# Two waits for stacked keys and queries, a reordered entry, a moved bias table and a moved shared product

## The edit

Entry of `xattn0`: Wk is loaded ahead of Wq, and `FIRST` has the four key products ahead of the four query products. Casts and low parts of the weights are made in ten pieces (`PIECES`: four of Wk, four of Wq, two of Wv) and are interleaved with the entry's other work; each product waits for its own piece. The bias table `relpad` is laid in `spread_own` and its store is issued after the loads of batch 2, and the zeroing DMAs are spread over batches 1 and 2. End of `xattn0`: the shared product `z11` is moved from the last slot to a place between the reciprocals and the `LATE` products. `xattn1`: the loads of the queries' stack are counted on a semaphore of their own (`late_in`), which PE waits for ahead of the scores of head 8, not of head 0.

```diff
-        relpad = oT_own[1][0:H1, 0:2, :].rearrange("p m s -> p (m s)")[:, 0:4 * P - 1]
+        relpad = spread_own[0:H1, 0:2, :].rearrange("p m s -> p (m s)")[:, 0:4 * P - 1]
...
-                     ("z10", 0, 6), ("z11", 0, 6), ("xf", -1, 6), ("logits", -1, 7))
+                     ("z10", 0, 6), ("xf", -1, 6), ("logits", -1, 7))
...
-        FIRST = ("ctx", "lat", "q0", "k0", "q1", "k1", "q2", "k2", "q3", "k3", "v0", "v1", "v2", "v3")
+        FIRST = ("ctx", "lat", "k0", "k1", "k2", "k3", "q0", "q1", "q2", "q3", "v0", "v1", "v2", "v3")
+        PIECES = [(1, slice(256 * i, 256 * (i + 1))) for i in range(4)] + [(0, slice(256 * i, 256 * (i + 1))) for i in range(4)] \
+            + [(2, slice(512 * i, 512 * (i + 1))) for i in range(2)]
+        BETWEEN = ("z11",)
...
-            for n, w in enumerate((Wq, Wkv[:, 0:INNER], Wkv[:, INNER:2 * INNER])):
+            for n, w in ((1, Wkv[:, 0:INNER]), (0, Wq), (2, Wkv[:, INNER:2 * INNER])):
                 sp.dma_start(w_rows[n], w.rearrange("(c p) n -> p c n", p=P)).then_inc(w_loaded[n], 16)
             sp.wait_ge(cn_ready, T)
             load(1)
             sp.dma_start(wo[:], Wo.rearrange("(j p) n -> p j n", p=P)).then_inc(wo_loaded, 16)
+            sp.wait_ge(cn_ready, T * 2)
+            load(2)
+            sp.wait_ge(tables_ready, 6)
+            sp.dma_start(scratch_rel, relpad.unsqueeze(1).to_broadcast([H1, P, 4 * P - 1])).then_inc(scratch_stored, 16)
             for w, rows in ((sw1, s1), (sw3, s3), (sw2, s2)):
                 sp.dma_start(rows, w.rearrange("(c p) n -> p c n", p=P)).then_inc(shared_loaded, 16)
-            sp.wait_ge(tables_ready, 6)
-            sp.dma_start(scratch_rel, relpad.unsqueeze(1).to_broadcast([H1, P, 4 * P - 1])).then_inc(scratch_stored, 16)
             for b in range(B):
-                if b + 2 < B:
+                if b and b + 2 < B:
                     sp.wait_ge(cn_ready, T * (b + 2))
                     load(b + 2)
                 if b >= 1:
                     spread(b - 1)
                 if b == 0:
                     sp.wait_ge(scratch_stored, 16)
-                    sp.wait_ge(consts_ready, 3)
-                    for j in range(ZERO_DMAS):
+                if b in (1, 2):
+                    if b == 1:
+                        sp.wait_ge(consts_ready, 3)
+                    for j in range((b - 1) * ZERO_DMAS // 2, b * ZERO_DMAS // 2):
...
+            def low_piece(i):                                     # DVE
+                n, at = PIECES[i]
+                dve.wait_ge(w_hi, i + 1)
+                nc.vector.tensor_tensor(w2[n][1][:, :, at], w_rows[n][:, :, at], w2[n][0][:, :, at].bitcast(F32), ALU.subtract).then_inc(w_lo, 1)
+            for step in range(4):
+                front(0, step)
+            low_piece(0)
+            take("ctx", 0)
+            low_piece(1)
+            take("lat", 0)
...
+            low_piece(2)
...
-            for n in range(3):
-                dve.wait_ge(w_hi, n + 1)
-                nc.vector.tensor_tensor(w2[n][1][:], w_rows[n], w2[n][0][:].bitcast(F32), ALU.subtract).then_inc(w_lo, 1)
+            for i in range(3, len(PIECES)):
+                low_piece(i)
...
             reciprocals(LAST)
+            for name in BETWEEN:
+                take(name, LAST)
             with_bias(LAST)
...
-                if (b, j) == (1, 0):
-                    act.wait_ge(scratch_stored, 16)
...
+            high_piece(0)                                         # ACT
+            high_piece(1)
             take("ctx", 0)
             take("lat", 0)
-            for n in range(3):
-                act.wait_ge(w_loaded[n], 16)
-                nc.scalar.copy(w2[n][0][:], w_rows[n]).then_inc(w_hi, 1)
-            for name in FIRST[2:]:
+            for i in range(2, 6):
+                high_piece(i)
+            for i, name in enumerate(FIRST[2:]):
                 take(name, 0)
+                if 6 + i < len(PIECES):
+                    high_piece(6 + i)
...
-                        pe.wait_ge(w_lo, {"q": 1, "k": 2}[name[0]])
+                        pe.wait_ge(w_lo, {"k": 1, "q": 5}[name[0]] + int(name[1]))
...
-                        pe.wait_ge(w_lo, 3)
+                        pe.wait_ge(w_lo, 9 + int(name[1]) % 2)
...
+        late_in = env["shared_loaded"]                            # xattn1
...
-                        sp.dma_start(stacked[name][p][at:at + DK, lo:M, :].bitcast(F32), rows).then_inc(stacks_in, 16)
+                        sp.dma_start(stacked[name][p][at:at + DK, lo:M, :].bitcast(F32), rows).then_inc(late_in if c0 else stacks_in, 16)
...
+                    if h + 2 == H // 2:
+                        pe.wait_ge(late_in, 48 + 128 * (b + 1))
...
-                            pe.wait_ge(stacks_in, 256 * (b + 2))
+                            pe.wait_ge(stacks_in, 128 * (b + 2))
...
-            pe.wait_ge(stacks_in, 384)
+            pe.wait_ge(stacks_in, 256)
             scores(0, 0, 0)
```

More of the change, by code:

```diff
@@ L568, in xattn0 @@
         where = {}
-        for i, use in enumerate([(n, 0) for n in FIRST] + [u for b in range(B) for j in range(PAIRS) for u in uses_at(b, j)] + [(n, LAST) for n in LATE]):
+        for i, use in enumerate([(n, 0) for n in FIRST] + [u for b in range(B) for j in range(PAIRS) for u in uses_at(b, j)] + [(n, LAST) for n in BETWEEN + LATE]):
             where[use] = (i % 2, i // 2)
@@ L942, in _, with high_piece @@
             nc.scalar.copy(router.wgT, ps_work[:, 1, 0:C * E].rearrange("p (c e) -> p c e", c=C)).then_inc(router.wgT_ready, 1)
+            def high_piece(i):
+                n, at = PIECES[i]
+                act.wait_ge(w_loaded[n], 16)
+                nc.scalar.copy(w2[n][0][:, :, at], w_rows[n][:, :, at]).then_inc(w_hi, 1)
+            high_piece(0)
+            high_piece(1)
             take("ctx", 0)
             take("lat", 0)
-            for n in range(3):
-                act.wait_ge(w_loaded[n], 16)
-                nc.scalar.copy(w2[n][0][:], w_rows[n]).then_inc(w_hi, 1)
-            for name in FIRST[2:]:
+            for i in range(2, 6):
+                high_piece(i)
+            for i, name in enumerate(FIRST[2:]):
                 take(name, 0)
+                if 6 + i < len(PIECES):
+                    high_piece(6 + i)
             exp(0)
@@ L1110, in _ @@
             sums(LAST, TWOS - 1)
-            for name in LATE:
+            for name in BETWEEN + LATE:
                 use(name, LAST)
```

## The program it belongs to

```python
x = x + tanh(g_xattn[0]) * L0_xattn(layernorm(x), ctx_1024)   # q = lat@Wq; k, v = split(ctx@Wkv)
x = x + tanh(g_ffn[0])   * L0_ffn(layernorm(x))               # y (32 experts, 4 each) + z
#   z = silu(xf @ sw1) * (xf @ sw3) @ sw2                     # the shared expert
x = x + tanh(g_xattn[1]) * L1_xattn(layernorm(x), ctx_1024)   # scores = q@k*SCALE + rel_bias
x = x + tanh(g_ffn[1])   * einsum('bsi,oi->bso', layernorm(x), sign(weight))
```

## Where the time went without the edit

| | |
|---|---|
| median of three runs | 1033.59 us (1026.87 to 1036.09) |
| the profiled execution's own time, its span | 1031.68 us, 1029.9 us |
| PE, DVE, ACT, POOL busy over the span | 926.9, 631.3, 516.0, 341.8 us |
| PE busy from 0 to 10, 10 to 20, 20 to 30 us | 0.39, 2.17, 5.08 us |
| PE busy from 100 to 150 us, 290 to 400 us | 50.00, 109.72 us |
| PE busy and granted clock, 710 to 720, 720 to 730, 730 to 740 us | 0.00, 4.38, 3.65 us; 0.59, 0.50, 0.50 |
| PE, DVE, ACT busy and granted clock, 850 to 1030 us | 156.02, 123.82, 119.49 us; 0.93 |

### Profiler output for the unedited kernel

One profiled execution on the slowest core, in us unless ns is written; L12 is line 12 of the kernel. 1 busy time (PEld: TensorE's weight loads), 2 busy tenths in 40 slices (PEclk: granted clock), 3 DMA queues, 4 the chain that ended last, 5 costly groups with the idle time before them and its releaser, 6 DMA issues. The chain is left out here.

```text
span 1029.9 us, 19976 instructions
## 1 busy us (share of the span) xinstructions
PE 926.9 (90%) x6422; PEld 724.5 (70%) x6422; DVE 631.3 (61%) x1810; ACT 516.0 (50%) x981; POOL 341.8 (33%) x366
## 2 busy tenths in 40 slices
PE   1999999999999999788999999983599989998994
PEld 0876777777777756557999999973467767776764
DVE  4445566667666556674565555664447777878762
ACT  3455353543535332013565565641367777777771
POOL 1000102231404030353444444446454646464000
PEclk9999999999999999998999999996579999999986
DMA  8998011212111020185666766737425345534400
GB/s 248 104 229 313 23 42 32 74 47 58 63 42 65 20 82 1 39 307 165 208 208 212 222 203 208 210 101 191 82 67 124 99 97 132 132 97 87 99 4 20
DMA packets 104477, 122.54 MB, mean 119 GB/s; under 512 B 12369, under 2 KB 91761, under 8 KB 104417
## 3 DMA queue, kind: packets, MB, share of 16 engines
q1 hardware_dynamic: 87008, 94.95, 35.0%
q0 software_dynamic: 6144, 16.34, 5.2%
q10 hardware_dynamic: 11264, 10.49, 2.9%
HBM read 80.13 MB, written 42.05 MB: 119 GB/s over the span
## 5 line engine op out<-in xcount | busy, mean ns | idle before, releaser
L916 ACT ACTIVATE a_probs<-a_scores 128x1024 f32<-128x1024 f32 x64 | 65.5, 1025 | 119.5 <-PE a_pv L1063 98.0
L2108 ACT ACTIVATE area<-area,c_max_neg 128x256 f32<-128x256 f32 x256 | 116.8, 510 | 15.7 <-DVE c_max_neg L2010 12.9
L2010 DVE CUSTOM_DVE_ANT_0 area<-c_scores,rel_bias 128x256 f32<-128x256 f32 x256 | 97.1, 420 | 42.1 <-issue 13.0
L2247 PE MATMUL c_turn<-ident,area 128*128 128x128 f32 x512 | 88.8, 299 | 11.6 <-ACT area L2108 10.8
L726 DVE TENSOR_SCALAR a_probs<-a_probs 128x1024 f32<-128x1024 f32 x64 | 44.5, 695 | 81.7 <-ACT a_probs L916 80.8
L2247 PEld LDWEIGHTS c_turn<-ident,area 128*128 128x128 f32 x512 | 57.2, 147 | 40.4 <-issue 21.2
L1550 PE MATMUL m_h<-m_xeT_hi,m_w_hi 128*128 128x320 f32 x256 | 80.0, 313 | 2.8 <-DVE m_xeT_lo L1409 2.7
L1286 POOL TENSOR_TENSOR m_w_lo<-m_w,m_w_hi 128x512 fp32r<-128x512 f32 x32 | 41.3, 1291 | 116.9 <-ACT m_w_hi L1442 115.4
L1551 PE MATMUL m_h<-m_xeT_lo,m_w_hi 128*128 128x320 f32 x256 | 79.6, 311 | 0.0
L1552 PE MATMUL m_h<-m_xeT_hi,m_w_lo 128*128 128x320 f32 x256 | 79.6, 311 | 0.0
L2238 PE MATMUL c_scores<-c_kS,c_qS 64*128 64x256 f32 x256 | 66.4, 344 | 14.3 <-DMA c_qS<-scratch_parts 12.6
(11 more groups left out here) (299 smaller groups left out, 2532.6 us busy)
## 6 DMA issues: line engine op xcount, KB each, us to landing
m_w<-in_L_ffn_w SPq DMA_DIRECT2D x96, 256.0 KB, 3.8
scratch_xe<-area SPq DMA_DIRECT2D x40, 256.0 KB, 3.5
m_xe<-scratch_xe SPq DMA_DIRECT2D x32, 256.0 KB, 2.6
scratch_oe<-m_oe ACTq DMA_DIRECT2D x32, 256.0 KB, 4.1
c_kS<-scratch_parts SPq DMA_DIRECT2D x64, 128.0 KB, 4.7
c_qS<-scratch_parts SPq DMA_DIRECT2D x64, 64.0 KB, 2.1
scratch_rel<-a_oT SPq DMA_DIRECT2D x1, 4088.0 KB
a_spread_own<-scratch_rinv SPq DMA_DIRECT2D x14, 256.0 KB, 3.9
```

Source lines behind the costliest of these rows:

```text
L916: nc.scalar.activation(probs[:, g % 2], ps_scores[:, g % 2], ACT.Exp, scale=SC).then_inc(exp_ready, 1)
L2010: nc.vector.tensor_tensor_reduce(s_neg[:, h % 2, t, :], ps_scores[:, h % 2, t, :], rel_bias[:, h, (1 - t) * P:(1 - t) * P + S], 1.0, 3.0e3 ...
L2108: nc.scalar.activation(probs[:, h % 2, t, :], s_neg[:, h % 2, t, :], ACT.Exp, bias=max_neg[:, h % 2, t:t + 1], scale=-1.0).then_inc(probs_ ...
L2247: ins = nc.tensor.transpose(ps_turn[:, h % 2, tk, tq * P:(tq + 1) * P], probs[:, h % 2, tq, tk * P:(tk + 1) * P], ident[:])
```

## Timing with the edit

The changed kernel took 1007.59 us (median of four runs, 1007.00 to 1010.94) where the kernel before took 1030.61 us in the same comparison (1026.87 to 1036.09). In the last of the comparisons further down, two of thirteen executions of the kernel before fell into a slow state of the chip (1464 and 4790 us) and are left out of every figure here.

A forecast was written before the change was run, and what follows sets the result against it. The prediction took the first stage to be bound by the PE from its first projection on. Entry 5.5, shared product 1.5, first scores 4 and later slots 5.5 sum to 16.5 us: 1033.6 becomes 1017 us, range 1009 to 1027 us.

The forecast's parts named there:

- the entry: First stage's entry: the first projection needs only a quarter of Wk besides the context and starts earlier, 5.5 us saved.
- the waits at the slots' ends: Last stage, five later slots: of 8.1 us of PE waits for the queries' second half, 5.5 us counted as saved.
- the 19 us: First stage's entry: the first projection should start at about 19 us instead of 24.92 us.
- an earlier start moves everything behind it: First stage: PE-bound almost without a gap from its first projection to its tail, so an earlier start moves all behind it.
- The last stage's first scores: Last stage, ahead of the first scores: the 4.55 us wait falls to about 0.5 us, 4 us saved.
- take a third back: Last stage's later slots: scalar and vector engine, close behind PE, may take some back, so 5.5 of 8.1 us count.
- a danger of the other side: Last stage: fewer gaps bring a lower clock; with casts delaying PE at the entry, 1040 us; slower by over 1%: 0.04.
- The moved shared product z11: First stage's end: the moved product fills PE's 2.8 us wait for the normalised rows, 1.5 us saved.

## Looking back

### Why the prediction was wrong

**The main cause of the outcome.** The time fell by 23 us, from 1030.61 to 1007.59 us. The larger part is the wait for the queries' second half in the last stage: with the separate count alone the kernel went from 1033.02 to 1019.75 us. The rest is the entry of the first stage: with all of the change but that count the kernel took 1023.88 us. The prediction named both, but gave 16.5 us for the sum and 1017 us for the time, with 1009 us as the lower end; 1007.59 us was measured. Two terms were sized too small, the entry and the waits at the slots' ends, and what the clock gave was not in the sum. Below, the lead is how much earlier the changed kernel's profile reaches the same matmul than the profile of the kernel before.

**The entry: 5.5 us said, 9.0 measured.** The prediction took the end of the context's low part, 18.80 us, as fixed, and let the first projection start at 19 us. But the diff also moves the scaling of the output bias, which waits for the gates' tanh, from ahead of the layer norm of batch 0 to behind it. In the kernel before DVE sat 6.72 us in that wait. The changed kernel starts its first projection at 15.93 us; with that one scaling put back in its old place it starts at 18.96 us. The step that failed is the 19 us, worked out from a context that is ready when it was before: the diff shows the moved wait as plainly as the pieces. (By its own 19 us the term was 5.9 us, not 5.5.) The claim that an earlier start moves everything behind it held nearly: the lead is 8.99 us at the first projection and 8.02 us ahead of the stage's last shared products. A stall near 81 us takes 0.9 us; three of the other five kernels with the changed pieces and order lost 0.6 to 1.2 us at the same place and two lost none there, and its cause stays open. The lead of 8.93 us at the stage's end is no proof of it, as z11's move and the clock had made the loss good. The moved bias table and the spread zeroing had no run of their own; with this lead no gain of theirs shows.

**The last stage's first scores: 4 us said, 3.87 measured.** The lead grows from 6.91 to 10.78 us there; 4.55 us of waiting for the DMA that brings the queries' second half became 0.68 us for the scalar engine's copy. This step was right.

**The slots' ends: 5.5 us said, 8.1 or more measured.** The prediction held that scalar and vector engine run close behind and take a third back. They took nothing that shows: from the last heads of slot 1 to the first scores of slot 6's batch the lead grows from 14.30 to 22.64 us, 8.3 us, against 8.1 us of waits before (five, of 1.3 to 2.3 us). On PE the next stretch of work simply began earlier, and the later wait, ahead of head 8, shows in no row of PE's waits after. With the waits at the slots' ends put back, and nothing else, the changed kernel took 1023.38 us, 15.8 us more by the medians of two comparisons. Its profile puts 9.5 us down to them, 6.8 of waiting and 2.7 of lower clock behind the longest; the rest stays open, and with both this wait and the one ahead of the first scores put back the kernel took no longer (1023.88 us).

**The granted clock, which the sum had not in it.** The kernel before ran 0.80 and 0.52 of full speed from 760 to 770 us, in slot 0, where the changed kernel kept 1.00 at the same heads; 3.5 us of the lead come from slot 0, where no wait was taken away. That the change brought this isn't shown: with the wait ahead of the stage's first scores put back such a stretch was there again, but also with only z11 put back, and it was absent with all of the stage's waits put back. After the 2.46 us wait at the end of slot 2 the kernel without the separate count ran at 0.50 from 825 to 835 us and lost 4 us on five heads; in the kernel with the slots' waits alone put back the wait at the same place cost 2.7 us more that way. It doesn't follow every wait: the profiled execution of before had no such stretch between slots 1 and 7, where its longest wait was 2.28 us. The prediction saw the clock only as a danger of the other side, that fewer gaps would be answered by a lower clock (1040 us). Two profiles show the opposite: it was behind a gap that the clock fell. The two levels are 1.2 and 2.4 GHz, and a pair of score matmuls took 0.79 us at the one and 0.49 us at the other. The Trainium skill says the same of matmul kernels in its page "TensorE: Matmul & The Clock Gate", section "HAM oscillation — how this bites in real kernels": a wait for a DMA between two bursts of matmuls can bring the engine back to its half rate, so that the next burst starts slow. By that rule the waits were worth more than their idle time, and the traces agree, at the wait of 2.4 us. In the time of the whole kernel it isn't clear of the noise: the separate count alone brought 13.3 us, for 11.9 us of idle time.

**The moved shared product z11: 1.5 us said, 0.8 measured.** The product was taken to fill the idle time in which PE waits for the reciprocals at the first stage's end. It did, since the wait of 2.8 us is gone, but a turn ahead of it now waits 2.48 us for the vector engine instead of 1.32. From the first matmul of the shared products to the output projection, the same work in every kernel, PE's idle time fell from 4.94 to 3.98 us. Where the clock stayed at 1.00, that stretch took 15.77 us with z11 in its old place and 15.00 us in its new one. The term was said at about twice its size. In the whole kernel z11's return cost 4.8 us by the medians (1012.43 against 1007.59 us, from two comparisons whose intervals overlap). Only 0.8 us of that is known to be z11's, and the rest stays open.

**How the misses add up.** In the two profiles the entry gave 3.5 us more than said, the slots' ends 2.8, slot 0 3.5 and the stretch behind the last slot's start 1.5 that were not in the sum, and z11, the stall near 81 us and the middle stage took back 0.7, 0.9 and 2.0. No one of them alone would carry 1017 us out of the range, and together they left it 1.4 us below.

**What took some back.** The middle stage cost 2.0 us of the lead, 1.5 of them at its end, at a clock of 0.96 and 0.87. Nothing in the change touches it. The work there took 6.5 us before and 8.0 us after. Of the six other kernels four have the same 8.0 us; the one with the separate count alone and the one with all but the count have 6.5 us. Which clock is granted there was not settled.

### What to carry to other kernels

When one semaphore counts several transfers, ask of each at which operation its bytes are first read, and count apart those that are read late: here half of the queries was read eight heads later than it was waited for, and the split brought 13 us at no cost in work. On an in-order engine look at every wait ahead of the first critical instruction, also at one that guards something trivial: a 0.35 us scaling held the whole entry up by 3 us. Where PE sets the pace, count a wait taken away in full, and add a chance for what the clock does behind it. When a piece of work is moved, compare two events with the same work between them, or the move hides its own gain.

### What the runs showed of the hardware

Executions of one program differ with the clock that they are granted. With five waits of 1.3 to 2.3 us in the slots and one of 4.5 us ahead of them, the kernel before took 1025.56 to 1040.08 us in thirteen executions of one comparison, the shortest at a mean clock of 0.963 and the longest at 0.950. The kernel that differs from it only in where it waits took 1018.96 to 1020.08 us in four.

In two profiles the fall to half speed came behind an idle time of 2.4 us, in one of them in a stretch where PE was busy for 2.55 of 5 us. A wait of 2.28 us in the kernel before was followed by no such stretch. The clock also fell in slot 0 where PE had no long idle time but was busy for 3.83 of 5 us (760 to 765 us of the kernel before). The same 3.83 of 5 us were granted 1.00 in the kernel with the separate count alone (760 to 765 us) and in the one with all but the count (750 to 755 us). That fall is present in three of eight profiles, with and without the wait ahead of it, and what decides it was not found.
